# Value tiles loaded two to a transfer, in a fused three-part transformer layer

## Chip, cores and metric

The kernel runs on one core of one Trainium2 chip. The metric is device time in microseconds, the median of several executions; below, one profiled execution is read in detail.

## What is computed

A batch of 16 sequences of 64 tokens, width 512, goes through three residual parts: attention over a long context (1601 positions per sequence), causal self-attention with 16 heads on latent projections, and a feed-forward part with ternary weights.

```python
x = x + xattn(layernorm(x), ctx, ctx, Wq, bq, Wk, bk, Wv, bv)   # ctx is (16, 1601, 512)
x = x + attn(layernorm(x), ...)                                 # causal, 16 heads, rotary
x = x + ffn(layernorm(x), W1, b1, W2, b2)                       # ternary weights, 8-bit activations

# the first of them:
q = Q @ Wq.T + bq;  k = ctx @ Wk.T + bk;  v = ctx @ Wv.T + bv
weights = softmax(q @ k.T / sqrt(512))
out = weights @ v
```

The kernel folds `Wq` and `Wk` into one matrix, so the scores come from the raw context. In the same way it multiplies the probabilities with the raw context first ("values") and the small result with `Wv` afterwards. So the context is read twice: once turned, as keys, and once as it lies, as values.

## The kernel before

Two sequences make a pair: 128 rows of queries on 128 partitions, eight pairs (i = 0 to 7). The main loop of TensorE (line 566) is software-pipelined over pairs: in step i it does the context attention of pair i, the self-attention of pair i-1 (`k`) and the feed-forward part of pair i-2 (`j`). After the loop, what is left of the last pairs is done with nothing of the context beside it.

**Tiles.** The 1601 context rows of each sequence are cut into NT = 13 tiles, twelve of 128 rows and one of 65 (`rows_of`, line 41). A value tile holds the rows of both sequences of the pair, `[128, 2, 512]` in float32, 512 KB, 4096 bytes a partition. The host lays it out that way (`layouts`, line 1397).

**Slots.** `val_ring` (line 62) has VSLOTS = 6 slots, 3 MB in all. `load_vals` (line 213) runs on SyncE's queue: tile n (counted over all pairs) goes to slot n % 6 and is issued when the semaphore `pv` says that tile n-6 has been consumed. Each slot has a semaphore of its own, which the transfer raises by 16.

**Use.** `values` (line 377) runs on TensorE: for each tile it waits for the slot, does one product per sequence (line 386) into bank 0, and raises `pv`. A float32 product shows as two matmul records, so a tile is four records. In a step with i >= 2 and i < 7 the order on TensorE is: tiles 0 and 1; the scores of the self-attention (`a_scores`, line 488); tiles 2 to 4; `f_out` (line 443, 16 matmuls of line 342); tiles 5 to 12; then `turn_x`, `a_probs`, `turn_y` (transposes, line 337), `query`, `a_mix`, `project`, `a_out`. In step 7 there is no `f_out` between the tiles; in step 0, `out_units` (line 523) stands between tiles 5 and 6.

**SyncE's order** (lines 258 to 273) in step i: keys of pair i (parts 2 and 3), x of pair i+1, keys of pair i+1 (parts 0 and 1), value tiles 6 to 12 of pair i, the store of result i-2, value tiles 0 to 5 of pair i+1. An instruction that waits holds up all that stands behind it on this queue. Keys go in halves of 800 KB through four slots of their own, each released by the score products.

Of the kernel before, what the change touches and what calls it, by code (L numbers as in the profile page):

```python
# [13 lines left out]
P = 128  # L14
B, T, D = 16, 64, 512
S = 1601
PAIR = 2
NP = B // PAIR
# [5 lines left out]
REM = S - FT * P  # L24
NT = FT + 1
KEYS = (401, 400, 400, 400)
KOFF = (0, 401, 801, 1201)
NG = len(KEYS)
KSLOTS, VSLOTS = 4, 6
LAG = 2  # L30
XSCALE = float(D) ** -0.5
ASCALE = float(HD) ** -0.5
# [8 lines left out]
def rows_of(t):  # L41
    return P if t < FT else REM


def build(nc, x, keys_in, vals_in, fold_in, wv_in, cp_in, ca_in, w1_in, w2_in, bd_in, wqk_in, cols_dram, rows_dram,
# [4 lines left out]
    with ExitStack() as stack:  # L50
        def sb(name, shape, dt=F32):
            return stack.enter_context(nc.sbuf_tensor(name, shape, dt))
# [3 lines left out]
        def sem(name):  # L56
            if name not in signals:
                signals[name] = stack.enter_context(nc.semaphore(name))
            return signals[name]

        key_ring = sb("key_ring", [P, KSLOTS * 4 * KEYS[0]])
        val_ring = sb("val_ring", [P, VSLOTS, PAIR, D])
# [137 lines left out]
        @block.sync  # L200
        def _(sp):
            def load_keys(i, c):
                for h in range(2):
                    if c >= 2:
                        sp.wait_ge(sem("s_half"), 8 * i + 2 * (c - 2) + h + 1)
                    elif i > 0:
                        sp.wait_ge(sem("s_half"), 8 * (i - 1) + 2 * (c + 2) + h + 1)
                    at = 8 * KOFF[c] + h * 4 * KEYS[c]
                    slot = c % 2 * 2 + h
                    to = key_ring[:, slot * 4 * KEYS[0]:slot * 4 * KEYS[0] + 4 * KEYS[c]]  # L210
                    sp.dma_start(to, keys_in[i, :, at:at + 4 * KEYS[c]]).then_inc(sem(f"keys_in{slot}"), 16)

            def load_vals(i, first, end):
                for t in range(first, end):
                    n = NT * i + t
                    if n >= VSLOTS:
                        sp.wait_ge(sem("pv"), n - VSLOTS + 1)
                    r = rows_of(t)
                    to = val_ring[0:r, n % VSLOTS, :, :].rearrange("p b d -> p (b d)")
                    sp.dma_start(to, vals_in[i, t, 0:r, :]).then_inc(sem(f"vals_in{n % VSLOTS}"), 16)  # L220

            def load_x(i):
                if i > 0:
                    sp.wait_ge(sem("xn"), i)
                    sp.wait_ge(sem("xb"), i)
                sp.dma_start(x_in[:, :], x_pairs[i]).then_inc(sem("x_in"), 16)

            def load_weight(src, n, stage):
                sp.dma_start(stages[stage], src[n]).then_inc(sem(f"stage_{STAGE_NAMES[stage]}"), 16)

            for k in range(KC):
                sp.dma_start(f_arena[:, 2 * D * k:2 * D * (k + 1)], fold_in[k]).then_inc(sem(f"fold_in{k}"), 16)
            load_x(0)
            load_keys(0, 0)
            load_keys(0, 1)
            for r in range(3):
                sp.dma_start(ca_raw[r], ca_in[r]).then_inc(sem(f"ca_in{r}"), 16)
            load_weight(w1_in, 3, 3)
            load_weight(w1_in, 2, 2)
            sp.wait_ge(sem("fold"), KC)  # L240
            sp.wait_ge(sem("accs"), 2)
            load_weight(w1_in, 0, 0)
            load_weight(w1_in, 1, 1)
            load_keys(0, 2)
            load_keys(0, 3)
            sp.wait_ge(sem("unit"), KC)
            sp.dma_start(cp_t, cp_in).then_inc(sem("cp_in"), 16)
            load_vals(0, 0, VSLOTS)
            sp.dma_start(wv_t[:, :, :], wv_in).then_inc(sem("wv_in"), 16)
            load_x(1)  # L250
            load_vals(0, VSLOTS, NT)
            load_keys(1, 0)
            load_keys(1, 1)
            for n, (part, stage) in enumerate(((3, 3), (2, 2), (0, 0), (1, 1))):
                sp.wait_ge(sem("tern"), n + 1)
                load_weight(w2_in, part, stage)

            for i in range(1, NP):
                k, j = stages_of(i)
                load_keys(i, 2)  # L260
                load_keys(i, 3)
                if i == 1:
                    load_vals(1, 0, VSLOTS)
                if i + 1 < NP:
                    load_x(i + 1)
                    load_keys(i + 1, 0)
                    load_keys(i + 1, 1)
                load_vals(i, VSLOTS, NT)
                if j is not None:
                    sp.wait_ge(sem("res"), j + 1)  # L270
                    sp.dma_start(out_pairs[j], x2s[j % NX][:, :]).then_inc(sem(f"stored{j % NX}"), 16)
                if i + 1 < NP:
                    load_vals(i + 1, 0, VSLOTS)
                if i == 1:
                    sp.wait_ge(sem("tern"), 6)
                    at, w = ROWS["b1"]
                    for n in range(4):
                        part = rows_dram[:, at + n * w // 4:at + (n + 1) * w // 4].to_broadcast([P, w // 4])
                        sp.dma_start(b1_row[:, n * w // 4:(n + 1) * w // 4], part).then_inc(sem("b1_in"), 16)
            for j in range(NP - LAG, NP):  # L280
                sp.wait_ge(sem("res"), j + 1)
                sp.dma_start(out_pairs[j], x2s[j % NX][:, :]).then_inc(sem(f"stored{j % NX}"), 16)
            for n in range(NX):
                sp.wait_ge(sem(f"stored{n}"), 16 * len(range(n, NP, NX)))
# [49 lines left out]
        def _(pe):  # L334
# [41 lines left out]

            def values(i, first, end):
                for t in range(first, end):
                    n = NT * i + t
                    pe.wait_ge(sem(f"vals_in{n % VSLOTS}"), 16 * (n // VSLOTS + 1))  # L380
                    if t % 4 == 0:
                        q = t // 4
                        pe.wait_ge(sem("pt_dve" if q % 2 else "pt_act"), 2 * i + q // 2 + 1)
                    r = rows_of(t)
                    for b in range(PAIR):
                        mm = nc.tensor.matmul(banks[0][b * T:(b + 1) * T, :], p_t[0:r, t, b * T:(b + 1) * T],  # L386
                                              val_ring[0:r, n % VSLOTS, b, :], start=(t == 0), stop=(t == NT - 1))
                    mm.then_inc(sem("pv"), 1)

            def probs(i, n):  # L390
# [149 lines left out]
            for k in range(KC):  # L540
                pe.wait_ge(sem(f"fold_in{k}"), 16)
                for m in range(KC):
                    mm = nc.tensor.matmul(banks[m], fold_raw[:, k, 0, m * P:(m + 1) * P], fold_raw[:, k, 1, :],  # L543
                                          start=(k == 0), stop=(k == KC - 1))
# [15 lines left out]
            for r, bank in enumerate((banks[2], banks[3], banks[7])):  # L560
                for c in range(KC):
                    mm = nc.tensor.matmul(bank[:, c * P:(c + 1) * P], cab_wide[:, r * KC + c, :], bd_raw[:, min(r, 1), :],
                                          start=True, stop=True)
# [815 lines left out]
def by_rows(w):  # L1379

    return w.reshape(-1, P, w.shape[1]).transpose(1, 0, 2)
# [9 lines left out]
def layouts(a):  # L1391
    ctx = a["ctx_1024"].reshape(NP, PAIR, S, KC, P)
    keys = [ctx[:, :, o:o + w, 2 * h:2 * h + 2, :].transpose(0, 4, 3, 1, 2).reshape(NP, P, 4 * w)
            for o, w in zip(KOFF, KEYS) for h in range(2)]
    padded = np.zeros((NP, PAIR, NT * P, D), np.float32)
    padded[:, :, 0:S] = a["ctx_1024"].reshape(NP, PAIR, S, D)
    vals = padded.reshape(NP, PAIR, NT, P, D).transpose(0, 2, 3, 1, 4).reshape(NP, NT, P, PAIR * D)
    bd = [blocks_on_diagonal(a["L0_attn_q2l_w"].T), blocks_on_diagonal(a["L0_attn_kv2l_w"].T), blocks_on_diagonal(a["L0_attn_l2o_w"])]
    cols = [a[n].reshape(-1, P).T for n in ("L0_xattn_bq", "L0_xattn_bk", "L0_attn_c_attn_b")]
    cols += [np.concatenate([a[n]] * GH).reshape(P, 1) for n in ("L0_attn_l2o_b", "L0_attn_wqk_b")]  # L1400
    rows = [a[n] for n in ("L0_attn_q2l_b", "L0_attn_kv2l_b", "L0_xattn_bv", "L0_attn_cproj_b", "L0_ffn_b2", "L0_ffn_b1")]
    return {
        "x": a["x"],
        "keys": np.concatenate(keys, axis=2),
        "vals": vals,
        "fold": np.concatenate([a["L0_xattn_Wq"], a["L0_xattn_Wk"]], axis=1).reshape(KC, P, 2 * D),
        "wv": by_rows(a["L0_xattn_Wv"].T),
        "cp": by_rows(a["L0_attn_cproj_w"].T),
        "ca": np.stack([by_rows(a["L0_attn_c_attn_w"][r * D:(r + 1) * D]) for r in range(3)]),
        "w1": a["L0_ffn_W1"].T.reshape(KC, P, F),  # L1410
        "w2": a["L0_ffn_W2"].T.reshape(4, 4, P, D).transpose(0, 2, 1, 3).reshape(4, P, F),
        "bd": np.stack(bd, axis=1),
        "wqk": blocks_on_diagonal(a["L0_attn_wqk_w"].T),
        "cols": np.concatenate(cols, axis=1),
        "rows": np.concatenate(rows).reshape(1, -1),
    }
# [15 lines left out]
```

## Time and profile before

| what | value |
|---|---|
| median of 3 runs | 573.98 us |
| lowest, highest | 571.93, 577.08 us |
| the profiled execution | 579.83 us |
| its span, first to last instruction | 578.0 us |
| mean granted TensorE clock | 0.976 |
| TensorE matmul busy | 540.8 us, 94% |
| VectorE busy | 349.9 us, 61% |
| ScalarE busy | 174.4 us, 30% |
| moved from HBM | 125.02 MB |

The page cuts the span into 40 equal slices of 14.45 us each; a digit is the busy share in tenths.

```profile
PE   6999899928999999999999999999999999899886
PEclk9999989977999999999999999999999999999898
DMA  8999999379456846675656745783578360600000
GB/s 305 421 413 410 357 418 327 144 284 392 147 197 245 296 162 245 229 246 229 228 196 234 292 144 188 257 328 100 188 260 312 122 225 1 238 1 18 3 2 36
```

TensorE is busy in nearly every slice from the second to the last but three. The DMA engines are full in the first seven slices, where weights, keys and the first values come in, and about half busy from there to the end of the context work. The profiled execution is 1% above the median, so times read in it are held against its own 579.83 us.

### The profile page before, as it was taken

Reading aid. Unit: us, or ns where it says so; the run is one execution under the profiler, and the core shown is the slowest. Engines: PE = TensorE matmul, PEld = TensorE weight load, DVE = VectorE, ACT = ScalarE, POOL = GpSimd, SP = SyncE. Lnnn points to the kernel's source line nnn. Section 1 sums busy time; section 2 is a strip of 40 time slices with the busy share of each in tenths; the row PEclk is TensorE's granted clock in tenths of the full one; section 3 lists DMA queues with packets and bytes.
Section 4 is the critical chain, followed back from the end, with each engine's and each line's share of the span. In section 5 each row is a group of like instructions: output and inputs, shape, how many; then the busy total and the mean of one; then the engine's idle time right before and its main releaser. Section 6 shows DMA issues by size and latency. Waiting matters only on the chain.

```text
span 578.0 us, 8754 instructions
## 1 busy us (share of the span) xinstructions
PE 540.8 (94%) x3476; PEld 277.3 (48%) x3476; DVE 349.9 (61%) x710; ACT 174.4 (30%) x430; POOL 42.1 (7%) x49
## 2 busy tenths in 40 slices
PE   6999899928999999999999999999999999899886
PEld 2775254504545364536444644554453545255653
DVE  5248843892677447942795268726774478356874
ACT  0142133231125313441145113431154034411541
POOL 0000100020110002000210011001100110010010
PEclk9999989977999999999999999999999999999898
DMA  8999999379456846675656745783578360600000
GB/s 305 421 413 410 357 418 327 144 284 392 147 197 245 296 162 245 229 246 229 228 196 234 292 144 188 257 328 100 188 260 312 122 225 1 238 1 18 3 2 36
DMA packets 30473, 127.70 MB, mean 221 GB/s; under 512 B 3928, under 2 KB 4312, under 8 KB 28768
## 3 DMA queue, kind: packets, MB, share of 16 engines
q1 hardware_dynamic: 28992, 125.91, 58.9%
q10 hardware_dynamic: 1440, 1.22, 0.6%
q8 instruction: 28, 0.46, 0.3%
q14 instruction: 13, 0.11, 0.1%
HBM read 125.02 MB, written 2.10 MB: 220 GB/s over the span
## 4 chain that ended last, share of the span: by engine, by line
PE 71%; DMA 11%; DVE 10%; issue 5%; ACT 1%; POOL 1%; SPq 0%; DVEq 0%; POOLq 0%
PE psum L342 28%; PE psum L373 11%; DMA val_ring<-in_vals 10%; PE psum L386 10%; PE psum L337 5%; PE psum L467 4%; DVE small L1014 3%; PE psum L543 3%; PE psum L519 2%; PE psum L393 2%; DVE f_arena L979 2%; DVE f_arena L980 2%; PE psum L503 2%; PE psum L478 1%; PE psum L488 1%
## 5 line engine op out<-in xcount | busy, mean ns | idle before, releaser
L386 PE MATMUL psum<-val_ring,p_t 128*64 128x512 f32 (+1 forms) x416 | 101.4, 621 | 19.5 <-DMA val_ring<-in_vals 19.3
L373 PE MATMUL psum<-key_ring,qk_t 128*64 128x400 f32 (+1 forms) x512 | 92.6, 505 | 0.0
L386 PEld LDWEIGHTS psum<-val_ring,p_t 128*64 128x64 f32 (+1 forms) x416 | 26.8, 139 | 83.7 <-issue 42.1
L373 PEld LDWEIGHTS psum<-key_ring,qk_t 128*64 128x64 f32 x512 | 34.1, 136 | 50.3 <-issue 48.8
L342 PE MATMUL psum<-wlat_t,x1n_t 128*128 128x512 f32 x128 | 57.9, 597 | 0.1
L342 PE MATMUL psum<-w_raw,f_arena 128*128 128x512 fp8e4 x240 | 54.3, 379 | 0.6 <-DVE f_arena L1000 0.6
L295 POOL TENSOR_TENSOR small<-small 128x1 f32<-128x1 f32 x24 | 19.1, 796 | 395.8 <-DVE small L940 395.8
L811 ACT ACTIVATE arena_a<-arena_a,small 128x64 f32<-128x64 f32 x112 | 37.2, 333 | 35.3 <-DVE small L1079 35.3
L342 PEld LDWEIGHTS psum<-w_raw,f_arena 128*128 128x128 bf16 x240 | 22.9, 98 | 34.2 <-issue 9.4
L342 PEld LDWEIGHTS psum<-wlat_t,x1n_t 128*128 128x128 f32 x128 | 23.6, 190 | 25.2 <-issue 24.3
L753 ACT ACTIVATE x1n_t<-psum 128x512 f32<-128x512 f32 x15 | 9.0, 597 | 79.6 <-PE psum L337 79.6
L789 ACT ACTIVATE f_arena<-f_arena 128x512 f32<-128x512 f32 x28 | 17.7, 631 | 47.3 <-DVE f_arena L1007 47.3
L342 PEld LDWEIGHTS psum<-xn_t,wqk_fold 128*128 128x128 f32 x256 | 30.2, 196 | 1.5 <-issue 1.0
L342 PE MATMUL psum<-xn_t,wqk_fold 128*128 128x128 f32 x256 | 30.6, 279 | 0.0
L342 PE MATMUL psum<-wv_t,scores 128*128 128x512 f32 x64 | 29.6, 605 | 0.7 <-ACT scores L753 0.7
L467 PE MATMUL psum<-wlat_t,x1n_t 128*64 128x256 f32 x256 | 29.0, 379 | 0.0
L342 PE MATMUL psum<-wout_t,qf_t 128*128 128x512 f32 x64 | 28.9, 594 | 0.0
L1283 DVE TENSOR_SCALAR scores<-psum,small 128x512 f32<-128x512 f32 x8 | 6.0, 751 | 37.7 <-PE psum L386 37.7
L753 ACT ACTIVATE f_arena<-psum 128x1024 bf16<-128x1024 bf16 (+1 forms) x16 | 15.2, 994 | 39.3 <-PE psum L432 35.2
L1007 DVE SCALAR_TENSOR_TENSOR f_arena<-psum,small,b_row 128x512 f32<-128x512 f32 x32 | 23.9, 750 | 4.6 <-PE psum L342 2.3
L337 PE MATMUL psum<-ident,arena_a 128*128 128x128 f32 x160 | 23.1, 282 | 3.3 <-DVE arena_a L1097 2.5
L1035 DVE TENSOR_TENSOR arena_a<-psum,blat_row 128x512 f32<-128x512 f32 x16 | 11.0, 689 | 24.2 <-PE psum L342 24.2
(186 smaller groups left out, 726.4 us busy)
## 6 DMA issues: line engine op xcount, KB each, us to landing
val_ring<-in_vals SPq DMA_DIRECT2D x96, 512.0 KB
key_ring<-in_keys SPq DMA_DIRECT2D x48, 800.0 KB, 6.8
key_ring<-in_keys SPq DMA_DIRECT2D x16, 802.0 KB, 6.3
f_arena<-in_w SPq DMA_DIRECT2D x4, 1024.0 KB, 16.1
val_ring<-in_vals SPq DMA_DIRECT2D x8, 260.0 KB
f_arena<-in_fold SPq DMA_DIRECT2D x4, 512.0 KB, 5.4
x_in<-in_x SPq DMA_DIRECT2D x8, 256.0 KB, 2.7
w_raw<-in_w SPq DMA_DIRECT2D x2, 1024.0 KB, 19.8
```

Source lines behind the costliest of these rows:

```text
L295: nc.gpsimd.tensor_tensor(col(ln_cols[n] + 9), col(ln_cols[n] + 8), col(half), ALU.pow).then_inc(sem(f"ln{n}_rstd"), 1)
L337: mm = nc.tensor.transpose(bank[:, m * P:(m + 1) * P], src(m), ident[:, :])
L342: mm = nc.tensor.matmul(bank, lhs(n), rhs(n), start=(n == 0), stop=(n == k - 1))
L373: mm = nc.tensor.matmul(bank[b * T:(b + 1) * T, 0:KEYS[c]], qk_t[:, 2 * h + kk, b * T:(b + 1) * T], key_unit(c, h)[:, kk, b, :], start=(h ...
L386: mm = nc.tensor.matmul(banks[0][b * T:(b + 1) * T, :], p_t[0:r, t, b * T:(b + 1) * T], val_ring[0:r, n % VSLOTS, b, :], start=(t == 0), s ...
L467: mm = nc.tensor.matmul(to, x1n_t[:, m, b * T:(b + 1) * T], w[:, :, e, :], start=(m == 0), stop=(m == KC - 1))
L543: mm = nc.tensor.matmul(banks[m], fold_raw[:, k, 0, m * P:(m + 1) * P], fold_raw[:, k, 1, :], start=(k == 0), stop=(k == KC - 1))
L753: return nc.scalar.activation(to, at, ACT.Copy)
L789: nc.scalar.activation(part, part, ACT.Gelu).then_inc(sem("gelu"), 1)
L811: done = nc.scalar.activation(att[:, h, :], att[:, h, :], ACT.Exp, bias=col(a_neg + h), accum_out=col(a_sum + h))
L1007: vec.scalar_tensor_tensor(f.hidden[:, n * D:(n + 1) * D], banks[2 + n], f.col(x_sc), b1_row[:, n * D:(n + 1) * D], ALU.mult, ALU.add).the ...
L1014: last = vec.tensor_reduce(f.col(h_max + n), f.hidden[:, n * D:(n + 1) * D], AX_X, ALU.max, apply_absolute_value=True)
```

## The change

The value tiles are grouped into units of two: NU = 7 units a pair, six of two tiles and one with the single tile 12. A unit is one transfer of 1 MB, 8192 bytes a partition; the last is 65 rows of 4096 bytes as before. The ring keeps its 3 MB but is now three slots of two tiles (USLOTS = 3), with three semaphores. Unit n is issued when unit n-3 has been consumed, both of its tiles. `values` still goes tile by tile, waits for the unit of its tile and raises `pv` after each. The host lays the two tiles of a unit side by side in each row.

```diff
-KSLOTS, VSLOTS = 4, 6
+NU = (NT + 1) // 2
+KSLOTS, USLOTS = 4, 3
+VSLOTS = 2 * USLOTS
...
             def load_vals(i, first, end):
-                for t in range(first, end):
-                    n = NT * i + t
-                    if n >= VSLOTS:
-                        sp.wait_ge(sem("pv"), n - VSLOTS + 1)
-                    r = rows_of(t)
-                    to = val_ring[0:r, n % VSLOTS, :, :].rearrange("p b d -> p (b d)")
-                    sp.dma_start(to, vals_in[i, t, 0:r, :]).then_inc(sem(f"vals_in{n % VSLOTS}"), 16)
+                for u in range(first, end):
+                    n = NU * i + u
+                    if n >= USLOTS:
+                        i0, u0 = divmod(n - USLOTS, NU)
+                        sp.wait_ge(sem("pv"), NT * i0 + min(2 * u0 + 2, NT))
+                    w = PAIR * D * min(2, NT - 2 * u)
+                    r = P if 2 * u + 1 < NT else REM
+                    s = n % USLOTS
+                    to = val_ring[0:r, 2 * s:2 * s + 2, :, :].rearrange("p t b d -> p (t b d)")[:, 0:w]
+                    sp.dma_start(to, vals_in[i, u, 0:r, 0:w]).then_inc(sem(f"vals_in{s}"), 16)
...
-            load_vals(0, 0, VSLOTS)
+            load_vals(0, 0, USLOTS)
...
-            load_vals(0, VSLOTS, NT)
+            load_vals(0, USLOTS, NU)
...
-                load_vals(i, VSLOTS, NT)
+                load_vals(i, USLOTS, NU)
...
-                    load_vals(i + 1, 0, VSLOTS)
+                    load_vals(i + 1, 0, USLOTS)
...
                 for t in range(first, end):
-                    n = NT * i + t
-                    pe.wait_ge(sem(f"vals_in{n % VSLOTS}"), 16 * (n // VSLOTS + 1))
+                    n = NU * i + t // 2
+                    pe.wait_ge(sem(f"vals_in{n % USLOTS}"), 16 * (n // USLOTS + 1))
...
-                                              val_ring[0:r, n % VSLOTS, b, :], start=(t == 0), stop=(t == NT - 1))
+                                              val_ring[0:r, 2 * (n % USLOTS) + t % 2, b, :], start=(t == 0), stop=(t == NT - 1))
...
-    padded = np.zeros((NP, PAIR, NT * P, D), np.float32)
+    padded = np.zeros((NP, PAIR, 2 * NU * P, D), np.float32)
...
-    vals = padded.reshape(NP, PAIR, NT, P, D).transpose(0, 2, 3, 1, 4).reshape(NP, NT, P, PAIR * D)
+    vals = padded.reshape(NP, PAIR, NU, 2, P, D).transpose(0, 2, 4, 3, 1, 5).reshape(NP, NU, P, 2 * PAIR * D)
```

## Rows read from the trace of the kernel before

**Rows 1.** The page: busy us (share of the span) and instructions of each engine.

```profile
PE 540.8 (94%) x3476; PEld 277.3 (48%) x3476; DVE 349.9 (61%) x710; ACT 174.4 (30%) x430; POOL 42.1 (7%) x49
```

**Rows 2.** The page: costliest groups; busy, mean ns | idle before, releaser.

```profile
L386 PE MATMUL psum<-val_ring,p_t 128*64 128x512 f32 (+1 forms) x416 | 101.4, 621 | 19.5 <-DMA val_ring<-in_vals 19.3
```

**Rows 3.** Waits, of all engines and of SyncE's queue: us in total, times, longest.

```profile
PE psum L386 <- DMA val_ring<-in_vals: 19.3, 15, 12.4
...
SPq L220 <- PE psum L386: 152.8, 80, 25.2
```

**Rows 4.** The chain that ended last, pairs 2, 4, 6: start, us, what.

```profile
195.91 4.33 DMA val_ring<-in_vals
...
201.36 1.90 PE psum L337 x16
...
316.94 4.92 DMA val_ring<-in_vals
...
323.84 1.90 PE psum L337 x16
...
440.41 4.60 DMA val_ring<-in_vals
...
446.13 1.90 PE psum L337 x16
```

**Rows 5.** Timeline of SyncE's queue, pair 4: start, us, what, count.

```profile
307.94 10.18 SPq L220 DMA_DIRECT2D val_ring<-in_vals  x7
...
316.94 1.19 SPq L220 DMA_DIRECT2D val_ring<-in_vals  x2
```

**Rows 6.** Timeline of TensorE, tail of pair 4: start, us [idle before].

```profile
315.82 5.37 PE L386 MATMUL psum<-val_ring,p_t 128*64 128x512 f32 x24
321.90 1.94 PE L386 MATMUL psum<-val_ring,p_t 128*64 128x512 f32 x8 [0.71 <-DMA val_ring<-in_vals]
```

**Rows 7.** TensorE in pair 0 (timeline, then chain), and the query of pair 4.

```profile
63.91 1.08 PE L386 MATMUL psum<-val_ring,p_t 128*64 128x512 f32 x4 [0.19 <-DMA val_ring<-in_vals]
65.20 1.08 PE L386 MATMUL psum<-val_ring,p_t 128*64 128x512 f32 x4 [0.21 <-DMA val_ring<-in_vals]
...
70.64 3.33 PE L386 MATMUL psum<-val_ring,p_t 128*64 128x512 f32 x8 [1.09 <-DMA val_ring<-in_vals]
...
76.73 4.22 PE psum L342 x32
...
325.74 3.57 PE psum L342 x32
```

**Rows 8.** Windows: engines' busy us, then PEclk, DMA share, GB/s.

```profile
76.00:87.00 11.00, 10.31 (x53) 6.69 (x54) 4.80 (x5) 5.00 (x8) 0.00 (x0) 0.91 1.00 414
```

**Rows 9.** The page's DMA issues (KB each, us to landing); first piece of the chain.

```profile
val_ring<-in_vals SPq DMA_DIRECT2D x96, 512.0 KB
...
x_in<-in_x SPq DMA_DIRECT2D x8, 256.0 KB, 2.7
...
0.74 3.66 DMA f_arena<-in_fold
```

**Rows 10.** The chain, pair 1.

```profile
121.27 9.80 DMA val_ring<-in_vals
...
133.13 6.33 DMA val_ring<-in_vals
```

**Rows 11.** The chain, pair 7.

```profile
496.90 6.57 DMA val_ring<-in_vals
...
505.46 1.04 PE psum L337 x8
```

**Rows 12.** TensorE near the end (timeline), and a window with its clock.

```profile
567.69 1.14 PE L432 MATMUL psum<-ident_b,f_arena 128*128 128x128 bf16 x16 [1.37 <-DVE f_arena L1315]
569.50 5.28 PE L440 MATMUL psum<-w_raw,f_arena 128*128 128x512 fp8e4 x16 [0.68 <-ACT f_arena L753]
...
569.60:572.80 3.20, 3.20 (x8) 1.03 (x8) 0.61 (x1) 0.00 (x0) 0.00 (x0) 0.50 0.22 82
```

More of the change, by code:

```diff
@@ L262, in _ @@
                 if i == 1:
-                    load_vals(1, 0, VSLOTS)
+                    load_vals(1, 0, USLOTS)
                 if i + 1 < NP:
```

## The prediction

> **What bounds the kernel now.** I read the page first. TensorE is busy 94% of the span [rows 1], so time is lost or won where TensorE has a gap, and the costliest matmul group is the one the change touches: line 386, with the value transfers as what ends most of its idle time [rows 2]. The view of waits sizes this from both sides: TensorE waits 19.3 us in all for value tiles, and SyncE's queue stands 152.8 us in front of value loads, waiting for TensorE to release slots [rows 3]. So nearly every value load is issued at the moment a slot comes free, and how long before its use that is decides whether TensorE waits.
>
> The chain of waits then shows one pattern in five of the eight pairs of sequences (i = 2 to 6). I call T5, T6, T7 the times at which tiles 5, 6, 7 have been consumed. In pair 4 the chain goes through a transfer issued at T5 = 316.94 and ends with the transposes at 323.84: 6.90 us from T5 to the end of the values [rows 4]. In the other four it goes through tile 12 (65 rows), issued at T6: 5.45 us from issue to end in the first and 5.72 in the last [rows 4]. SyncE's queue shows T6 0.86 us after T5 (two issues in 1.19 us, the second taking 0.33) [rows 5], so T5 to end is 6.31 and 6.58, some 6.45. TensorE's own rows for pair 4 show six tiles (5 to 10) in 5.37 us, a gap of 0.71, then tiles 11 and 12 in 1.94 [rows 6]. The slack of the ring is thus already used up at the tail: tiles 11 and 12 arrive just late. All other loads of a steady pair are early: the seven issues are spread over 10.18 us [rows 5] and their data is wanted only after the 16 matmuls of f_out.
>
> **The change, part by part.**
>
> *Fewer issues.* Each pair has 7 value issues instead of 13. SyncE's queue waits far more than it works [rows 3], so the saved issue slots cover nothing: 0. If that cover were missing, six issues of 0.33 us [rows 5] would be 2 us a pair, all on a queue that waits.
>
> *Bytes and rate.* The bytes are the same; a row in a transfer becomes 8 KB instead of 4 KB. Value tiles of 512 KB come 1.29 us apart when the queue is full (63.91 to 65.20) [rows 7], which is 406 GB/s; with 8 KB rows of weights in the queue the stretch 76 to 87 moved 414 GB/s [rows 8]. That is 2% at best, under 0.03 us a tile: 0, bound -0.6 us in the whole kernel (the seven late tiles of pairs 0, 1 and 7, 21 in all).
>
> *The first three units of a pair.* They are issued when the pair before is done with its values, some 40 us before their use: 0. Here the new order on SyncE also keeps its place: the third unit waits for tile 12, as the sixth tile did.
>
> *The wait that grows.* Tile 10 was issued when tile 4 was done, and now comes in one transfer with tile 11, issued at T5. Between those two moments lies f_out, so tile 10 loses all of that lead. It is wanted four tiles after T5, 4 x 0.86 = 3.44 us. The trace has no 1 MB transfer alone in an idle queue, so its time L is bounded: from the lone 256 KB load of x, 2.7 us [rows 9], plus three more 256 KB at half of 1.29 us each, 4.6; from the first 512 KB load of the kernel, 3.66 us [rows 9], plus 1.29, 4.95; and where the queue is as slow as in pair 4, 4.92 [rows 4] + 1.29 = 6.2. I take 4.8, between the first two, for four of the steady pairs, as their T5 transfer was not what they waited for, and 6.2 for one, as pair 4 is one in five. Then tiles 10, 11 and 12 follow, 1.94 + 0.86 = 2.8 us. From T5 to the end: 4.8 + 2.8 = 7.6 instead of 6.45, **+1.15**; in the slow pair 9.0 instead of 6.9, **+2.1**.
>
> *The second wait.* Tile 12 is now issued at T7, since its slot held tiles 6 and 7. Issued at T6 its end came after 5.45 to 5.72 us [rows 4]; from T7 = T5 + 1.72 that is 7.2 to 7.4. It lies beside the 7.6 and just under it, so the two are not added. Queued behind this wait on SyncE are the store of a result and the first units of the next pair, each 0.86 us later; nobody wants them for tens of us.
>
> The Trainium skill puts a transfer at about 2.0 us plus its bytes over 436 GB/s (DMA: Bandwidth & Descriptors, Anatomy of one DMA; told of the path issued from GpSimd). By that, 1 MB would take 4.4 us, the first path 7.2 us, and the steady pairs would gain only about 0.9 us each from the later tile 12. The trace shows more for 512 KB (3.66) than that rule's 3.2, so the sum stays with rows.
>
> *Pair 0.* The queue is full here, so the pair is limited by arrival: tiles 11 and 12 began at 70.64 and took 3.33 us, since the clock fell to its low level beside them [rows 7]. Now tile 10 arrives with tile 11, so three tiles follow the arrival: one more of 3.33 / 2 = 1.7 us. The query product behind it ran 4.22 us, against 3.57 at full clock in pair 4 [rows 7]; if the clock comes back at the same moment as before, up to 0.65 of the delay is regained. 1.0 to 1.7, **+1.2**.
>
> *Pair 1.* The 12.4 us of [rows 3] are TensorE's wait for tile 6, whose transfer takes 9.80 us behind keys in the queue [rows 10]. It must now wait for tile 7 too, 1.29 us; its last tile has 6.33 us from issue to landing [rows 10], now issued one tile later. 0.86 to 1.29, **+1.2**.
>
> *Pair 7.* No f_out stands between the tiles, and the loads run in a chain: tile 11 issued at 496.90 took 6.57 us and the values ended at 505.46 [rows 11]. The stream now starts one tile later (0.86) and three tiles follow the last pair instead of two (0.86): **+1.7**.
>
> *Sum:* 4 x 1.15 + 2.1 + 1.2 + 1.2 + 1.7 = 10.8 us. Since TensorE has hardly a gap elsewhere and the DVE, ACT and POOL steps behind each tail are released by it, all of it reaches the end. The profiled execution took 579.83 us, 578.0 of them span, so it would become 590.6. The median of the runs is 573.98, 5.85 below; the same addition gives 584.8, **584.5** rounded, 1.8% slower.
>
> **The rivals.**
>
> *Clock.* The new gap in a steady pair is 4.8 - 3.44 = 1.4 us, against 0.71 in pair 4 now [rows 6]. Late in the kernel a gap of 1.37 us followed by one of 0.68 stands right ahead of a stretch at the low level, 1.2 GHz [rows 12]. If the new gaps do the same, the three tiles behind take 1.67 instead of 0.9 us each, +2.3 a pair: one or two pairs give 587 to 590, all five 596. Against it: between the new gap and the next there are tiles back to back. Chance 0.2.
>
> *Hidden.* If most of L is fixed and a 1 MB transfer lands within 6.45 - 2.8 = 3.65 us of T5, and tile 12 within 3.7 of T7, the steady pairs pay nothing, and only pairs 0, 1 and 7 do: +4.1, **578**, within 1%. It needs 1 MB in what 512 KB takes alone, or the waits to be halved in some other way. Chance 0.2.
>
> *Faster.* The larger transfers would have to move bytes faster. The point is a pair of tiles in a full queue in 2 x 0.9 = 1.8 us, TensorE's own pace, where it is now 2.58. Then the waits of 19.3 us less the 12.4 of pair 1 (which is the queue of keys) go: -6.9, **567**. Against it: that is 580 GB/s, and rows of 8 KB went at 414 [rows 8]. Chance 0.05. The Trainium skill speaks for this side: it wants transfers of at least 1 MiB, for three quarters of the peak or more (same page, Bandwidth); here a queue full of 512 KB ones is already at 406 GB/s.
>
> That the change would not do what it says is no case: line 220's transfers become the 1 MB ones by the diff alone, and nothing else loads values.
>
> **How the numbers follow.** Forecast 0.55. Its own range is 581 to 589: with L = 4.6 and the low ends of pairs 0 and 1 the sum is 5 x 0.95 + 1.0 + 0.86 + 1.7 = 8.3, less 0.6; with L = 6.2 in three of the steady pairs it is 2 x 1.15 + 3 x 2.55 + 1.7 + 1.3 + 1.7 = 14.7. The others: clock 0.2, hidden 0.2, faster 0.05. About 1% is what a measurement of this kernel can tell from no change, as its runs lie within 571.93 to 577.08. Slower by over 1% (above 579.7): nearly all of the forecast and the clock, 0.70. Within 1%: hidden and the bottom of the forecast, 0.24. Faster: 0.06. The range for 8 in 10 reaches from half of the hidden case, 576, to one or two pairs with the low clock and a slow queue, 592.
>
> **What would show it.** In the profile after: steady pairs with a gap of 1.2 to 1.6 us ahead of tile 10 (12 matmuls behind it, not 8) and a period about 1.1 us longer; SyncE's issue at T5 followed by one 1.72 us later; pair 1's wait near 13.7 us; TensorE's total wait for values near 19.3 + 9. Wrong if the gap stays under 0.7 us (L too high), if it stands ahead of tile 12 alone (the second wait binds), or if a low-clock stretch appears between 136 and 540 us.

## The result and the profile after

The changed kernel takes 587.39 us in the median (584.05 to 590.95, 4 executions) beside 574.36 us for the kernel before: a ratio of 1.0227, interval 1.015 to 1.0303. Run again beside other kernels it came out at 587.19 us, ratio 1.0219 (1.0186 to 1.0251). It is slower by 13 us; 10.8 were forecast. One execution of a kernel shown below, the changed one with its last three tiles single, took 1914.18 us, in a slow state; it is left out of that kernel's ratio, and the profile taken of it is not read.

The page of the changed kernel, slices and groups (busy, mean ns | idle before, releaser), then its DMA issues:

```profile
PE   7999799909999899989999899989998999799786
PEclk9999999969999999999999999999999999999999
...
L391 PE MATMUL psum<-val_ring,p_t 128*64 128x512 f32 (+1 forms) x416 | 99.1, 611 | 30.6 <-DMA val_ring<-in_vals 30.4
...
val_ring<-in_vals SPq DMA_DIRECT2D x48, 1024.0 KB
```

TensorE's idle time ahead of the value products grew from 19.3 [rows 2] to 30.4 us. The clock row has to be read beside it: in this execution the clock left its high level only once before the end (the 6), where the one before lost it also in pair 0 and near the end. So the profiled execution is the fastest of its four, at a mean clock of 0.987, and the one before, at 0.976, took longer than any of the timed ones of its kernel; the other three of the changed kernel ran at 0.976, 0.977 and 0.980. Between the two profiles the span grew by 4.2 us only, and one cannot read the 13 us off them as a whole. One can read them stage by stage.

The chain of waits of the changed kernel (start, us, what), pairs 2 to 4 and 6:

```profile
192.74 5.18 DMA val_ring<-in_vals
...
201.00 1.90 PE psum L342 x16
...
255.46 5.00 DMA val_ring<-in_vals
...
319.59 5.28 DMA val_ring<-in_vals
...
325.99 1.90 PE psum L342 x16
...
443.17 5.01 DMA val_ring<-in_vals
...
451.02 1.90 PE psum L342 x16
```

The transposes of line 342 mark the end of a pair's values, as those of line 337 did. From pair 2 to pair 6 the period is (451.02 - 201.00) / 4 = 62.51 us, where it was (446.13 - 201.36) / 4 = 61.19 [rows 4]. The transfers in the chain are now the 1 MB ones, issued at T5 and landing 5.0 to 5.2 us later; in pair 4 it is tile 12, issued at T7 = 319.59. From T5 = 192.74 to 201.00 it takes 8.26 us, in pair 6 7.85; it was 6.31 to 6.90.

TensorE's timeline at the tail of pair 4 shows the gap and where it stands:

```profile
316.75 4.51 PE L391 MATMUL psum<-val_ring,p_t 128*64 128x512 f32 x20
322.87 3.13 PE L391 MATMUL psum<-val_ring,p_t 128*64 128x512 f32 x12 [1.60 <-DMA val_ring<-in_vals]
```

Five tiles (5 to 9), 1.60 us of nothing, then tiles 10, 11 and 12. Before, six tiles, 0.71 us and two tiles [rows 6]. The last three take 3.13 us and not 2.80, as tile 12 too is a little late here: behind the 1 MB unit it needed 5.28 us from its issue.

Pairs 0, 1 and 7 in the chain of the changed kernel:

```profile
70.99 2.80 PE psum L391 x12
...
119.12 11.08 DMA val_ring<-in_vals
...
130.24 8.03 PE psum L391 x28
138.27 1.90 PE psum L342 x16
...
501.78 7.56 DMA val_ring<-in_vals
...
509.38 2.80 PE psum L391 x12
512.18 1.04 PE psum L342 x8
```

From the end of pair 1 (138.27) to the end of pair 6 (451.02) are 312.75 us, 7.2 more than before (140.58 to 446.13). Pair 7 takes 512.18 - 451.02 = 61.16 us instead of 59.33, 1.8 more. Pairs 0 and 1 together end 2.3 us earlier than before, and what follows the last values took 2.5 us less. These two were not bought by the change. In pair 0, three tiles took 2.80 us at the high clock where two had taken 3.33 [rows 7], and the stretch after pair 7 held no low-clock interval like that of [rows 12].

### The profile page after: what moved, and what is told of

It reads as the page before. It is cut to its first block, busy times and chain, and to the rows that moved or that the text cites. A ratio compares the mean times of both kernels' runs of the same rounds, so it can differ in the third digit from the quotient of the medians.

```text
span 582.2 us, 8706 instructions
## 1 busy us (share of the span) xinstructions
PE 533.0 (92%) x3476; PEld 273.9 (47%) x3476; DVE 349.8 (60%) x710; ACT 174.4 (30%) x430; POOL 42.2 (7%) x49
## 4 chain that ended last, share of the span: by engine, by line
PE 68%; DMA 13%; DVE 10%; issue 5%; ACT 1%; POOL 1%; SPq 1%; DVEq 0%; POOLq 0%
PE psum L347 28%; DMA val_ring<-in_vals 13%; PE psum L391 11%; PE psum L378 10%; PE psum L342 5%; PE psum L472 4%; DVE small L1019 3%; PE psum L548 3%; DVE f_arena L984 2%; DVE f_arena L985 2%; PE psum L508 2%; PE psum L398 1%; PE psum L483 1%; PE psum L493 1%; DVE f_arena L1012 1%
## 5 line engine op out<-in xcount | busy, mean ns | idle before, releaser
L391 PE MATMUL psum<-val_ring,p_t 128*64 128x512 f32 (+1 forms) x416 | 99.1, 611 | 30.6 <-DMA val_ring<-in_vals 30.4
```

## The experiments

All ratios are to the kernel before, run beside each on the same chip. The period is read as above, between the ends of pairs 2 and 6. Each period is that of one profiled execution, and all are held against the one profile of the kernel before, whose four single periods in this stretch were 61.05 to 61.37 us.

| kernel | median us | ratio (interval) | period us | against before |
|---|---|---|---|---|
| before | 574.36 | 1 | 61.19 | |
| changed | 587.39 | 1.0227 (1.015 to 1.0303) | 62.51 | +1.32 |
| changed, again | 587.19 | 1.0219 (1.0186 to 1.0251) | 62.63 | +1.44 |
| changed, two halves a unit | 598.01 | 1.0382 (1.0318 to 1.0446) | 63.66 | +2.47 |
| before, tile 10 late | 580.10 | 1.0098 (1.0069 to 1.0128) | 61.85 | +0.66 |
| before, tile 12 late | 576.77 | 1.0037 (1.0009 to 1.0066) | 61.26 | +0.07 |
| before, both late | 579.11 | 1.0056 (1.0037 to 1.0074) | 62.27 | +1.08 |
| changed, last three tiles single | 577.60, 578.50 | 1.005 (1.0016 to 1.0083), 1.0102 (1.0052 to 1.0153) | 61.38 | +0.19 |
| changed, f_out after tile 5 | 574.88 | 1.0000 (0.9977 to 1.0022) | 61.00 | -0.19 |
| before, f_out after tile 5 | 570.88 | 0.9944 (0.9928 to 0.996) | 60.44 | -0.75 |
| changed, filled gaps | 587.00 | 1.021 (1.0178 to 1.0241) | 62.61 | +1.42 |

### Two transfers for one unit

The size of a transfer alone is put back; when a unit is issued and what TensorE waits for (here through `landed`, a function that counts a slot's transfers) stay as changed.

```diff
-                    sp.dma_start(to, vals_in[i, u, 0:r, 0:w]).then_inc(sem(f"vals_in{s}"), 16)
+                    for o in range(0, w, PAIR * D):
+                        sp.dma_start(to[:, o:o + PAIR * D], vals_in[i, u, 0:r, o:o + PAIR * D]).then_inc(sem(f"vals_in{s}"), 16)
...
-                    pe.wait_ge(sem(f"vals_in{n % USLOTS}"), 16 * (n // USLOTS + 1))
+                    pe.wait_ge(sem(f"vals_in{n % USLOTS}"), 16 * landed(n))
```

> The changed kernel, but each unit of two tiles is loaded by two transfers of 512 KB, issued one right behind the other when the whole unit's slot is free; TensorE waits for both. Theory (the moment of issue and the wait for both tiles cost, not the size of a transfer): as the changed kernel, a gap of 1.6 to 2.0 us ahead of tile 10 in pairs 2 to 6, ratio to before 1.02 to 1.025. Rival (a 1 MB transfer takes longer in itself): the gap falls under 0.9 us and the ratio to 1.01 or less.

The ratio is 1.0382, worse than both theories had it. So the 1 MB size is no cost beside two halves; with the same gating, they are worse than one whole. TensorE's timeline shows how, in pair 4 and pair 5, with the window behind the second gap (busy us, then PEclk, DMA share, GB/s):

```profile
323.55 2.80 PE L397 MATMUL psum<-val_ring,p_t 128*64 128x512 f32 x12 [1.92 <-DMA val_ring<-in_vals]
...
386.63 4.49 PE L397 MATMUL psum<-val_ring,p_t 128*64 128x512 f32 x12 [2.43 <-DMA val_ring<-in_vals]
...
387.30:390.50 3.20, 3.20 (x10) 0.74 (x7) 0.00 (x0) 0.00 (x0) 0.00 (x0) 0.50 0.77 309
```

The second half is issued some 0.37 us behind the first, and the gap is 1.92 us instead of 1.60. In pair 5 it is 2.43 us, and there the clock fell to 1.2 GHz: three tiles took 4.49 us instead of 2.80. The same happened in pairs 6 and 7. Pairs 3 and 4 had a period of 62.7 us and pairs 5 and 6 one of 64.6. This is the clock rival of the prediction, seen: +1.7 to 1.9 a pair where it strikes (2.3 had been worked out; the three tiles took 1.5 us each and not 1.67).

### Which of the two moments of issue costs

```diff
-                        sp.wait_ge(sem("pv"), n - VSLOTS + 1)
+                        sp.wait_ge(sem("pv"), n - VSLOTS + 1 + (t == 10))
```

> The kernel before, but tile 10 is issued when tile 5 is consumed, together with tile 11; tiles keep a transfer and a semaphore each. Theory (the lead lost by tile 10 costs only together with the wait for the whole unit): tile 10 lands about 3.5 us after that, when it is wanted, tile 11 about 4.9 us after, so a steady pair gets 0.3 to 0.6 us longer: +2 to +3.5 us in all, ratio 1.003 to 1.007. Rival (the lost lead is the whole loss): a gap of 1.5 us or more ahead of tile 10, +7 us from pairs 2 to 6, ratio 1.012 or more.

The same line with `(t == 12)`:

> The kernel before, but tile 12 is issued when tile 7 is consumed instead of tile 6. Theory (the second wait costs by itself what the prediction said, and is hidden in the changed kernel only by the first): pairs 2 to 6 get 0.86 us longer each, gap ahead of tile 12 near 1.3 us, +4.3 us, ratio 1.006 to 1.010. Rival (tile 12 only waits because it is queued behind tile 11, and alone it is quick): it lands within 4 us of its issue, under +1.5 us in all, ratio below 1.003.

And with `(t in (10, 12))`:

> The kernel before with the moments of issue that the changed kernel has at the tail: tile 10 when tile 5 is consumed, tile 12 when tile 7 is; every tile still has its own transfer and its own semaphore. Theory (two causes add up: the late issue, 0.64 us a pair by the run with tile 10 late, and the wait for a whole unit, which makes tile 10 wait for tile 11's bytes): period of pairs 2 to 6 61.8 to 62.1 us, 0.5 to 0.8 under the changed kernel's 62.6, ratio 1.010 to 1.014. Rival (the moments of issue are all of it): period 62.4 us or more, ratio 1.018 or more.

Tails of pair 4, in this order: tile 10 late; tile 12 late (its transfer in the chain, then its products); both late.

```profile
320.25 2.17 PE L386 MATMUL psum<-val_ring,p_t 128*64 128x512 f32 x8 [0.79 <-DMA val_ring<-in_vals]
```

```profile
318.94 4.05 DMA val_ring<-in_vals
...
323.03 1.08 PE L386 MATMUL psum<-val_ring,p_t 65*64 65x512 f32 x4 [0.70 <-DMA val_ring<-in_vals]
```

```profile
320.12 1.08 PE L386 MATMUL psum<-val_ring,p_t 128*64 128x512 f32 x4 [0.72 <-DMA val_ring<-in_vals]
321.80 1.08 PE L386 MATMUL psum<-val_ring,p_t 65*64 65x512 f32 x4 [0.60 <-DMA val_ring<-in_vals]
```

With tile 10 late, the gap stands ahead of tile 11, which now follows tile 10 in the queue: +0.66 us a pair, just over the upper end of what was expected. The whole ratio, 1.0098, is above it; 3.3 of the 5.5 us are in the period, the rest is in no stage that the profile sets apart. With tile 12 late, the transfer takes 4.05 us from its issue, where it took 4.60 one tile earlier [rows 4] (3.73 to 4.07 over the five pairs): it had been waiting behind tile 11, so the later issue is nearly free, +0.07 a pair, and the 0.86 expected does not come. Here the rival expected the mechanism rightly, though the ratio, 1.0037, lies between the two. With both late, tile 12 stands behind a late tile 11 again and pays: +1.08, more than 0.66 and 0.07 together, and above the 62.1 us expected. The moments of issue are thus some four fifths of a steady pair's loss. What is left to the changed kernel's +1.32 to 1.44, some 0.3 us, falls to the wait for the whole unit or to the units ahead of the tail, and no run here sets these two apart. The run with two halves, which has both, took 62.7 us in its pairs at full clock. The ratio with both late, 1.0056, is lower than the period lets one expect (5 x 1.08 = 5.4 us, 0.9%), and stays unexplained; its pair 7 took 58.7 us, 0.6 less than before.

### The tail undone

The first ten tiles stay in 1 MB units; tiles 10, 11 and 12 are single, each issued when tile n-6 is consumed.

```diff
+                    if u >= NU - 2:
+                        for t in range(2 * u, min(2 * u + 2, NT)):
+                            sp.wait_ge(sem("pv"), NT * i + t - VSLOTS + 1)
...
+                            sp.dma_start(to, vals_in[i, u, 0:r, o:o + PAIR * D]).then_inc(sem(name), 16)
+                        continue
...
+                    if t == NT - 2:
+                        pe.wait_ge(sem("vals_odd"), 16 * (i + 1))
```

> The changed kernel, but the last three tiles of each pair (10, 11, 12) are single transfers again, each issued as soon as its half of a slot is free; the first ten tiles stay in 1 MB units. Theory (all of the loss in the steady pairs sits in that tail): period of pairs 2 to 6 back to 61.2 us, gap 0.4 to 0.7 us ahead of tile 11 or 12; pairs 0 and 1 end as before, pair 7 up to 0.9 us later: ratio 0.999 to 1.003. Rival (large transfers cost wherever they are): ratio 1.01 or more. Second rival (large transfers gain where the queue is full): below 0.997.

> The kernel of the run before with tiles 10 to 12 as single transfers, once more, for a readable profile: the first ten tiles of a pair in 1 MB units, the last three single. Theory: period of pairs 2 to 6 at 61.2 us as in the kernel before, gap 0.4 to 0.7 us ahead of tile 11 or 12, and the rest of the ratio of 1.005 in pair 7, where unit 3 is issued one tile later. Rival (large transfers cost wherever they are): the period stays above 62 us.

Tail of pair 4, second run:

```profile
321.20 1.08 PE L401 MATMUL psum<-val_ring,p_t 65*64 65x512 f32 x4 [0.31 <-DMA val_ring<-in_vals]
```

The period is back to 61.38 us: of the 1.3 us a steady pair had lost, 1.1 were in these three tiles. Pair 7 takes 60.99 us, 1.7 more than before, close to the changed kernel's +1.8: its tile 6 comes in a unit issued one tile later. The two together are 2.6 us, about the first run's 1.005, which is itself above the 1.003 expected; the second run's 1.0102, in which one of four executions took 585.20 us, is not explained by its profile. So large transfers ahead of the tail cost at most some 0.2 us a pair in pairs 2 to 6, and gain nothing either.

### f_out behind tile 5

`f_out` is moved one tile on, in the steps that have it. T5 then lies 3.6 us earlier against the use of tiles 10 and 11.

```diff
-                values(i, 2, 5)
+                values(i, 2, 6)
                 if i == 0:
-                    values(i, 5, 6)
...
-                values(i, 6 if i == 0 else 5, NT)
+                values(i, 6, NT)
```

On the changed kernel:

> The changed kernel with f_out behind tile 5: the unit of tiles 10 and 11 is issued 3.5 us earlier against its use. Theory (most of the loss is that f_out no longer covers its landing): the gap of 1.6 to 1.8 us ahead of tile 10 is gone, under 0.5 us remains ahead of tile 12, period 60.9 to 61.3 us, ratio 1.004 to 1.010. Rival (the late tile 12 binds as soon as tile 10 does not): a gap of 1.2 us or more ahead of tile 12, period over 62 us, ratio 1.015 or more.

On the kernel before:

> The kernel before, with f_out moved behind tile 5 instead of in front of it, so that tile 11 is issued 3.5 us earlier against its use and tile 12 is alone in the queue. Theory (the tail's lead decides): no gap over 0.2 us ahead of tiles 11 and 12 in pairs 2 to 6, period 60.7 us, -2.5 us in all, ratio 0.993 to 0.998. Rival (tile 12, still issued behind f_out, stays late): the gap of 0.4 to 0.7 us stays, ratio 0.999 to 1.001.

The changed kernel with the move (chain, then timeline), tail of pair 4; then pair 7 (chain, then timeline):

```profile
315.22 3.59 DMA val_ring<-in_vals
...
318.86 1.08 PE L391 MATMUL psum<-val_ring,p_t 65*64 65x512 f32 x4 [0.25 <-DMA val_ring<-in_vals]
...
492.21 8.30 DMA val_ring<-in_vals
...
495.05 1.94 PE L391 MATMUL psum<-val_ring,p_t 128*64 128x512 f32 x8 [2.88 <-DMA val_ring<-in_vals]
```

The kernel before with the move:

```profile
311.17 6.23 PE L386 MATMUL psum<-val_ring,p_t 128*64 128x512 f32 x28
```

In the changed kernel the gap ahead of tile 10 is gone in four of the five steady pairs (pair 3 still had one of 0.8 us), and tile 12, alone in the queue, lands 3.59 us after its issue at T7, so 0.25 us is left of its wait. The period of 61.00 is inside the expectation, the ratio of 1.0000 better than it. Pair 7, where no f_out stands between the tiles, gains nothing: it took 61.92 us (503.36 - 441.46), 2.6 more than before. So a move of one product group takes 12.3 us off the changed kernel, down to the time of the kernel before. In the kernel before, all seven tiles behind f_out run in one piece, 28 matmuls in 6.23 us without a gap. All periods are 60.44 us, and at 0.9944 it beats the kernel before by 3.8 us. With f_out behind tile 5 in both, the two-tile units still cost 4.0 us (574.88 against 570.88).

### Clock

Six products of the identity stand where TensorE waits for tile 10 (in pair 7 for tile 6 too), so the array works in the gap.

```diff
+                    if i > 1 and (t == 10 or (t == 6 and i == NP - 1)):
+                        keep_warm(6, banks[3][:, 0:P])
```

> The changed kernel with six products of the identity into a free bank (about 1.5 us at full clock, nothing of the result uses them) ahead of tile 10 in pairs 2 to 7 and ahead of tile 6 in pair 7, where TensorE waits for the transfer anyway. Theory (3 to 4 of the 13 us are the clock, which falls after some of the new gaps): no stretch at the low clock between 140 and 505 us, clock cost back to that of the kernel before (about 8 to 9 us in a run), ratio 1.015 to 1.018. Rival (the clock has no part in it): ratio stays 1.021 or more.

> The changed kernel again, beside the others on one chip. Theory: ratio 1.02 to 1.025; a gap of 1.6 to 1.8 us ahead of tile 10 in pairs 2 to 6, and in executions with a mean clock of 0.98 or less one or more of these gaps is followed by a stretch at the low clock, as in the run with two halves.

First the changed kernel run again: a gap in pair 2 and the window behind it. Then the filled one: the products in pair 4 and a window from pair 2 into pair 7.

```profile
196.04 4.49 PE L391 MATMUL psum<-val_ring,p_t 128*64 128x512 f32 x12 [1.93 <-DMA val_ring<-in_vals]
...
196.40:199.60 3.20, 3.20 (x10) 0.97 (x8) 0.00 (x0) 0.00 (x0) 0.00 (x0) 0.50 0.94 365
```

```profile
324.36 1.60 PE L352 MATMUL psum<-ident 128*128 128x128 f32 x12
...
141.00:505.00 364.00, 361.26 (x2438) 184.52 (x2438) 221.61 (x481) 112.34 (x282) 28.92 (x29) 1.00 0.59 211
```

In the changed kernel a gap of 1.93 us in pair 2 is followed by a stretch at the low clock, and so is one of 2.23 in pair 7; gaps of 1.78 to 1.81 in pairs 3 to 6 of the same execution were not.

Most of the loss does not need the clock, as the first profile of the changed kernel shows. From 141 us, behind the end of pair 1, into pair 7 both it and the kernel before ran at full clock (windows; before, then changed):

```profile
141.00:505.00 364.00, 358.93 (x2400) 178.22 (x2398) 222.87 (x483) 116.45 (x306) 28.90 (x29) 1.00 0.60 215
...
141.00:512.00 371.00, 357.39 (x2379) 175.81 (x2377) 221.26 (x481) 114.77 (x303) 28.93 (x29) 1.00 0.59 210
```

So the 7.2 us of pairs 2 to 6 and the 1.8 of pair 7 were lost at full clock, as gaps. To size this over all executions, span x mean clock gives the time at full clock, and the rest of the span is what the clock took at most, as it counts low stretches in which TensorE waited anyway. In the medians, the kernel before has 564.6 + 7.4 us beside 573.5 + 12.0 for the changed one in this group of runs (564.0 + 9.1 for before in an earlier group, 574.5 + 12.6 for the changed kernel's first). So 9 to 10.5 us of the loss are there at full clock, which agrees with the 9.0 of the profile, and at most 3.5 to 4.6 come through the clock.

With the gaps filled there is no low stretch between 141 and 505 in the profiled execution, nor behind it; what the clock took there lies ahead of 141 us, where no product was put in:

```profile
0.00:141.00 141.00, 117.44 (x648) 61.98 (x649) 80.38 (x134) 36.60 (x83) 8.07 (x15) 0.93 0.86 339
```

In the medians it has 575.3 + 10.2 us, beside 566.0 + 7.4 for the kernel before in its group, so 2.8 of the 3.5 to 4.6 us are left. The loss against the kernel before is 11.4 us, where the changed kernel run again had 12.5: 1.1 us back, which the intervals (1.0178 to 1.0241 and 1.0186 to 1.0251) do not set apart from nothing. The expectation of 1.015 to 1.018 failed. The clock's share of the 13 us is thus 3.5 to 4.6 us at most, some 1 us by what the filled gaps brought back, and not settled.

## Why the prediction was right, and where it was not

**The tail of the steady pairs: right in place and mechanism.** The gap stands ahead of tile 10, with 12 matmuls behind it, SyncE's issues follow T5 and T7, and in the chain the 1 MB transfer has replaced tile 12 in four of the five pairs. Pairs 2 to 6 lost 7.2 us; the sum had 4 x 1.15 + 2.1 = 6.7. The term L was put at 4.8 in four pairs and at 6.2 in one. It measured 5.0 to 5.3 us wherever the chain goes through it, in both profiles: the slow pair did not come, and the others were 0.2 to 0.5 above the value taken. That these two errors partly cancel in the sum is luck. The gap is 1.6 to 1.9 us, not 1.2 to 1.6.

**The second wait: its mechanism was wrong.** The prediction carried tile 12's time from issue to landing over unchanged. That time was the queue behind tile 11: issued a tile later it lands sooner after its issue (4.05 us, 3.59 when alone), and by itself the later issue costs 0.07 us a pair instead of 0.86. Behind a 1 MB unit it takes longer, 5.3 to 5.6 us where the chain goes through it, and is then 0.2 to 0.3 us late behind tile 11. The error did little harm because the step was not added.

**Pairs 0 and 1: missed in the sum.** They were put at +1.2 each, and together they ended 2.3 us earlier. For pair 0 the clock hides the term: the changed kernel's first profile kept the high clock there, and the pair ended at 73.79 us (70.99 + 2.80), where it had been 73.97. The kernel with the filled gaps is the changed one in this pair, and its profile had the low clock beside the last tiles as the kernel before had:

```profile
70.42 4.46 PE L393 MATMUL psum<-val_ring,p_t 128*64 128x512 f32 x12 [1.99 <-DMA val_ring<-in_vals]
```

It ended at 74.88, 0.9 us later than before, so at a like clock the term is there, a little under its range of 1.0 to 1.7.

In pair 1 the step itself failed. TensorE's timeline, the kernel before and then the changed one:

```profile
115.07 3.65 PE L386 MATMUL psum<-val_ring,p_t 128*64 128x512 f32 x16
131.12 7.90 PE L386 MATMUL psum<-val_ring,p_t 128*64 128x512 f32 x24 [12.39 <-DMA val_ring<-in_vals]
139.50 1.08 PE L386 MATMUL psum<-val_ring,p_t 65*64 65x512 f32 x4 [0.48 <-DMA val_ring<-in_vals]
...
113.02 3.65 PE L391 MATMUL psum<-val_ring,p_t 128*64 128x512 f32 x16
130.24 8.03 PE L391 MATMUL psum<-val_ring,p_t 128*64 128x512 f32 x28 [13.56 <-DMA val_ring<-in_vals]
```

The wait for tile 6 did grow by 1.2 us, to 13.6 where 13.7 was forecast. But from the start of tile 2 to the end of the values the pair took 25.25 us instead of 25.51. Tile 12 is no longer waited for (0.48 us before), though it is issued a tile later. That moment lies some 3 us behind 130.24 (two tiles in 3.33 us at the low clock in [rows 7]), and it had landed by 137.2, so within some 4 us: most of what its 6.33 us had above that was queue again, and the prediction carried it over. The rest, 0.95 us, is a shorter stretch at the low clock behind the wait (granted 0.50 from 131 to 136 us before, 0.51 from 130 to 134 after). The other 2.05 us of the earlier end were there before tile 2 began. Across the kernels run, the end of pair 1 varied from 136.1 to 140.9 us with no order by kind.

**Pair 7:** +1.8 measured where +1.7 was summed, but not by those parts alone. TensorE's timeline has the largest gap ahead of tile 6, not at the end:

```profile
504.21 1.94 PE L391 MATMUL psum<-val_ring,p_t 128*64 128x512 f32 x8 [2.46 <-DMA val_ring<-in_vals]
506.68 1.94 PE L391 MATMUL psum<-val_ring,p_t 128*64 128x512 f32 x8 [0.54 <-DMA val_ring<-in_vals]
509.38 2.80 PE L391 MATMUL psum<-val_ring,p_t 128*64 128x512 f32 x12 [0.77 <-DMA val_ring<-in_vals]
```

In the second run of the changed kernel the same pair took 63.42 us, +4.1, with a low-clock stretch in it.

**The clock** was a rival outside the sum. None of the low-clock stretches that the prediction named as a sign appeared between 136 and 540 us in the first profile of the changed kernel; in the second there were two, in the tails of pairs 2 and 7. So it strikes in single pairs of single executions, and it may stand for the 2 us by which 13 exceeds 10.8, but the run with filled gaps doesn't confirm this. The forecast of 1.8% against 2.2 to 2.3% measured is thus partly the right terms and partly luck: a missed +2.4 in pairs 0 and 1 made room for a longer L in four pairs and for what the clock takes.

**Hidden and faster** both fell: no 1 MB transfer at a tail landed within 3.65 us, and TensorE's wait for values grew to 30.4 us. The Trainium skill wants transfers of at least 1 MiB (DMA: Bandwidth & Descriptors, Bandwidth). At equal gating one whole transfer did beat two halves here, 1.0227 against 1.0382; against six single slots the larger ones lost, as the lead of the ring decided. The Trainium skill's fixed part plus bytes (same page, Anatomy of one DMA) gives an estimate of 4.4 us for 1 MB; the trace's 5.0 to 5.3 decides.

## To carry to other kernels

When a ring's slots are grouped, each slot is released later and is usable later, by up to a tile on either side, at the same memory. If loads are issued on release, measure the time from a release to the use of what it lets in, before and after; where that lead is already under the time of one transfer, coarser slots cost lead that the larger transfers did not give back here. First look for other work that can stand between the last release and its use: here moving one product group by one tile was worth 12.3 us to the changed kernel and 3.8 us to the one before. A ring with one unit more, at more memory, was not tried.

## What was not expected of the hardware

Two transfers of 512 KB issued 0.37 us apart, in place of one of 1 MB, made the gap up to 0.6 us longer and the kernel 10.6 us slower, about half of it by way of the clock by the accounting above (17.3 us beside 12.6). The length of a single gap did not tell whether the clock would fall: gaps of 1.93, 2.05, 2.23 and 2.43 us were followed by 1.2 GHz, while 1.92 in another execution, 1.78 to 1.83 in many pairs, 2.46 ahead of tile 6 in pair 7 of the changed kernel and 2.88 at the same place with f_out moved were not. And the small transfer of tile 12 took 4.6 us behind a 512 KB one and 3.59 us alone, so a landing time read in a queue isn't the transfer's own.
